# Reciprocals of the softmax sums sent through HBM instead of through TensorE, and the attention loop written out

**Trace summary.** How to read it: one execution, slowest core, us unless ns; L and a number is a source line. 1 busy time by engine, 2 the same in 40 slices (tenths; PEclk the granted TensorE clock), 3 DMA queues, 4 the chain that set the end, 5 groups by cost and what they waited for, 6 DMA issues and landing times.

```text
span 1816.9 us, 28033 instructions
## 1 busy us (share of the span) xinstructions
PE 1683.9 (93%) x8519; PEld 1011.6 (56%) x8521; DVE 1078.9 (59%) x2980; ACT 908.6 (50%) x2193; POOL 171.0 (9%) x278
## 2 busy tenths in 40 slices
PE   5879997799999999899999998999999999999996
PEld 2468885455555555455555554555555555555565
DVE  7763333566666666467666665666666656566652
ACT  2213332466464646374746473647473737474731
POOL 5024432010100010000100010001000000000000
PEclk8759998799999999999999999999999999999998
DMA  7724443010000010100000101001001000000000
GB/s 232 279 61 143 128 124 102 29 48 1 27 10 1 1 61 10 37 1 16 21 1 1 53 19 37 1 5 32 1 1 47 1 24 1 1 1 1 1 24 12
DMA packets 59078, 72.31 MB, mean 40 GB/s; under 512 B 16628, under 2 KB 44872, under 8 KB 58808
## 3 DMA queue, kind: packets, MB, share of 16 engines
q1 hardware_dynamic: 50088, 58.77, 9.8%
q0 software_dynamic: 5344, 10.72, 2.4%
q10 hardware_dynamic: 3504, 1.06, 0.2%
HBM read 50.61 MB, written 19.92 MB: 39 GB/s over the span
## 4 chain that ended last, share of the span: by engine, by line
PE 73%; DVE 5%; issue 3%; ACT 3%; DMA 0%; POOL 0%; ACTq 0%; DVEq 0%; POOLq 0%
PE pj L1523 18%; PE pj L1611 17%; PE pj L1617 8%; PE pj L1589 6%; PE sp L1547 5%; PE ob L1572 5%; PE sp L1557 4%; PE pj L1531 3%; PE pj L1513 1%; PE pj L1581 1%; DVE ssum L1806 1%; DVE direct L1816 1%; PE pj L1595 1%; PE pj L1599 1%; PE pj L1623 1%
## 5 line engine op out<-in xcount | busy, mean ns | idle before, releaser
L1523 PE MATMUL pj<-wqkv,xT 128*128 128x512 f32 x768 | 348.4, 604 | 6.1 <-issue 5.5
L1611 PE MATMUL pj<-xsq,w 128*128 128x512 f32 (+3 forms) x748 | 325.2, 579 | 7.0 <-DVE hid L1890 4.5
L1692 ACT ACTIVATE prob<-prob,nm 128x256 f32<-128x256 f32 (+1 forms) x512 | 239.2, 469 | 65.9 <-DVE nm L1829 65.7
L1523 PEld LDWEIGHTS pj<-wqkv,xT 128*128 128x128 f32 x768 | 146.3, 194 | 179.7 <-issue 179.7
L1829 DVE CUSTOM_DVE_ANT_0 prob<-sp,mask 128x256 f32<-128x256 f32 (+1 forms) x512 | 167.9, 384 | 112.5 <-issue 112.5
L1611 PEld LDWEIGHTS pj<-xsq,w 128*128 128x128 f32 (+1 forms) x748 | 135.4, 191 | 137.0 <-issue 128.1
L1557 PEld LDWEIGHTS sp<-ident,prob 128*128 128x128 f32 x896 | 107.7, 142 | 91.7 <-issue 71.0
L1572 PE MATMUL ob<-pT,vv 128*64 128x128 f32 x1792 | 120.6, 280 | 28.0 <-DVE pT L1425 21.7
L1617 PE MATMUL pj<-hid,w 128*128 128x512 f32 (+3 forms) x340 | 140.5, 568 | 1.2 <-DVE hid L1890 1.2
L1557 PE MATMUL sp<-ident,prob 128*128 128x128 f32 x896 | 128.9, 276 | 12.4 <-ACT prob L1692 12.2
L1795 DVE TENSOR_TENSOR direct<-qkraw,tabs 128x1024 f32<-128x1024 f32 x64 | 78.3, 1223 | 90.9 <-ACT qkraw L1663 90.9
(11 more groups left out here) (301 smaller groups left out, 2268.5 us busy)
## 6 DMA issues: line engine op xcount, KB each, us to landing
w1x<-w_folded SPq DMA_DIRECT2D x72, 128.0 KB, 2.6
slots_y<-yt SPq DMA_DIRECT2D x36, 256.0 KB, 2.2
x1tok<-in_x_dram SPq DMA_DIRECT2D x10, 512.0 KB, 4.3
w1m<-in_L_ffn_w_dram SPq DMA_DIRECT2D x8, 512.0 KB, 6.8
w2m<-in_L_ffn_w_dram SPq DMA_DIRECT2D x8, 512.0 KB, 8.8
x_after_moe<-x1tok SPq DMA_DIRECT2D x8, 512.0 KB
x1out<-x_after_moe SPq DMA_DIRECT2D x8, 512.0 KB, 3.5
out_dram<-x1out SPq DMA_DIRECT2D x7, 512.0 KB, 2.9
```

Of the source, the lines that this page charges most:

```text
L1523: mm = pe.matmul(o[:, :], xs(s, c, w * P, P), wqkv[:, l, c, k * INNER:(k + 1) * INNER], start=(c == 0), stop=(c == DC - 1))
L1611: mm = pe.matmul(o[0:P if j == NJ - 1 else HJ[j], 0:tn], cols, h[:, c, t0:t1], start=(c == 0), stop=(c == DC - 1))
L1692: ins = a.activation(prob[:, g % 4, hh, 0:n], prob[:, g % 4, hh, 0:n], ACT.Exp, bias=nm[:, g % 4, hh:hh + 1], scale=-1.0, accum_out=rs[:, ...
```

**Timings so far.**

| what | value |
|---|---|
| time, median of three (lowest to highest) | 1814.92 us (1814.35 to 1815.34) |
| span of the profiled execution | 1816.9 us |
| TensorE (PE) busy, matmuls | 1683.9 us, 93% |
| VectorE (DVE) busy | 1078.9 us, 59% |
| ScalarE (ACT) busy | 908.6 us, 50% |
| TensorE's share of the chain that ended last | 73% |
| in each 180 us from 440 to 1700 us: PE / DVE / ACT busy | 172.6 to 175.4 / 108.1 to 116.8 / 94.4 to 103.5 us |
| granted TensorE clock in the same stretches | 0.98 to 1.00 of full speed |
| waits of TensorE for "issue" ahead of the projection (L1523) | 5.5 us in 2 waits, longest 2.8 us |
| ScalarE's copy of the spread reciprocals (L1703) | 64 times, median 574 ns |
| last window: widening copy starts (426 to 429 ns long) / multiply by the reciprocals starts | 1756.3 us / 1759.5 us |

**Task.**

```python
def _layer(x, wqkv, qs, ksc, wo, lg, lb, w1, b1, w2, b2):
    h = shift_token(x)
    q, k, v = jnp.split(h @ wqkv, 3, axis=-1)        # 8 heads of 64
    q = l2norm(q) * qs
    k = l2norm(k) * ksc
    q, k = rotary_xpos(q, k)
    o = local_attention(q, k, v)                     # windows of 128 tokens
    x = x + o.reshape(b, n, INNER) @ wo
    h = shift_token(x)
    h = layernorm(h) * lg + lb
    a, g = jnp.split(h @ w1 + b1, 2, axis=-1)
    return x + (a * jax.nn.gelu(g)) @ w2 + b2

def local_attention(q, k, v):
    ...
    sim = jnp.einsum('bhwid,bhwjd->bhwij', bq, bk)   # own window and the one before
    sim = jnp.where(mask, -jnp.finfo(sim.dtype).max, sim)
    attn = jax.nn.softmax(sim, axis=-1)
    return jnp.einsum('bhwij,bhwjd->bhwid', attn, bv)
```

**Patch.** VectorE writes the reciprocals into the first 8 of 32 columns and transposes them in blocks of 32 by 32, so each block of 32 tokens has its 8 heads on 8 partitions. SyncE stores the four blocks to a small tensor in HBM and reads it back twice, once for each half of the partitions, each row spread over 64 partitions, into the tile that `fin` multiplies by. The transposes on TensorE, their use of a projection bank and ScalarE's copy are gone; the order of the steps is otherwise kept, with `spread` where `turn_r` stood. Since the number of bank uses in a trip of the loop is then no multiple of three, the loop is written out as three copies of its body, and banks are counted through them.

```diff
-            rr = sb("rr", [P, H])
+            rr = sb("rr", [P, Q])
+            rrT = sb("rrT", [P, 2, Q])
-            rr_wide = sb("rr_wide", [P, H, DH])
+    rrT_d = nc.dram_tensor("reciprocals", [2, H, P], F32, kind="Internal").ap()
...
+            def ring(u, i):
+
+                n = i * USE + u
+                return n % NP, n // NP
...
             def walk(eng, one, later):
                 for st in own_order(first, later):
                     one(st, 0)
-                with eng.Fori(0, ITER - 1) as i:
+                for i in range(ITER - 1):
                     for st in own_order(body, later):
                         one(st, i)
...
+                        elif st["kind"] == "rr":
+                            win = st["win"]
+                            sp.wait_ge(inverted, at(win, i, WIN, 2, 2))
+                            for b in range(P // Q):
+                                sp.dma_start(rrT_d[win % 2, :, b * Q:(b + 1) * Q], rrT[b * Q:b * Q + H, win % 2, :]
+                                             ).then_inc(rr_stored, 16)
+                        elif st["kind"] == "spread":
+                            win = st["win"]
+                            sp.wait_ge(rr_stored, at(win, i, WIN, 16 * (P // Q), 16 * (P // Q)))
+                            wait(sp, o_ready, at(win, i, WIN))
+                            rows_ = rrT_d[win % 2].rearrange("(c a) t -> a c t", a=2)
+                            for par in range(2):
+                                sp.dma_start(rb[par * DH:(par + 1) * DH, :, :],
+                                             rows_[par].partition_broadcast(DH)).then_inc(rb_in, 16)
...
-                        elif kind == "turn_r":
-                            pe.wait_ge(inverted, at(st["win"], i, WIN, 2, 2))
-                            o = bank(u, i)
-                            for c in range(IC):
-                                mm = pe.transpose(o[:, c * P:(c + 1) * P],
-                                                  rr_wide[:, 2 * c:2 * c + 2, :].rearrange("p h d -> p (h d)"),
-                                                  ident[:, :])
-                            mm.then_inc(proj_full, 1)
...
-                        elif kind == "turn_r":
-
-                            wait(a, o_ready, at(st["win"], i, WIN))
-                            o = wait_full(a, u, i)
-                            a.copy(rb[:, :, :], o[:, :].rearrange("p (c t) -> p c t", c=IC)
-                                   ).then_inc(proj_taken[u % NP], 1)
...
                         elif kind == "rr":
                             win = st["win"]
-                            wait(v, o_ready, at(win, i, WIN))
+                            wait(v, rr_stored, at(win, i, WIN, 16 * (P // Q), -16 * (P // Q)))
                             v.wait_ge(exp_done, at(win, i, WIN, 4, 4))
-                            v.reciprocal(rr[:, :], rs[:, win % 2, :]).then_inc(inverted, 1)
+                            v.reciprocal(rr[:, 0:H], rs[:, win % 2, :]).then_inc(inverted, 1)
                             v.wait_ge(inverted, at(win, i, WIN, 2, 1))
-                            v.tensor_copy(rr_wide[:, :, :], rr[:, :].unsqueeze(2).to_broadcast([P, H, DH])
-                                          ).then_inc(inverted, 1)
+                            v.transpose(rrT[:, win % 2, :], rr[:, :]).then_inc(inverted, 1)
                         elif kind == "fin":
                             win = st["win"]
-                            wait_taken(v, st["turn_r_use"], i)
+                            v.wait_ge(rb_in, at(win, i, WIN, 32, 32))
                             v.wait_ge(pv_done, at(win, i, WIN, 4, 4))
```

More of the change, by code:

```diff
@@ L84 @@
 ORDERS = [line.split() for line in """
[L85 to L88, removed]
+    qkv rope score:0 score:1 square_sum rr norm turn_p:0 turn_p:1 turn_p:2 turn_p:3 turn spread pv:0 pv:1 fin
+    score:0 score:1 qkv turn_p:0 rope rr turn_p:1 square_sum norm spread turn_p:2 turn_p:3 turn pv:0 pv:1
+    score:0 fin' score:1 qkv rr turn_p:0 rope turn_p:1 square_sum turn_p:2 spread turn_p:3 norm pv:0 turn pv:1 fin
+    score:0 score:1 turn_p:0 rr qkv turn_p:1 rope square_sum turn_p:2 turn_p:3 spread pv:0 norm pv:1 turn fin
 """.strip().split("\n")]
@@ L208, in head_of @@
     return 4 * (g // 2) + g % 2 + 2 * hh
-USES = dict(qkv=3, turn=2, turn_r=1, wo=1, mean=1, var=1, gate=1, value=1, down=1, load=DC, rotate=DC, lead=1, lead_rot=1, out=NW)
+USES = dict(qkv=3, turn=2, wo=1, mean=1, var=1, gate=1, value=1, down=1, load=DC, rotate=DC, lead=1, lead_rot=1, out=NW)
 def number(steps, c):
@@ L221, in number @@
         st["use"] = c.take("use", len(st["wins"]) if kind == "out" else USES.get(kind, 0))
-        if kind in ("qkv", "rope", "square_sum", "norm", "turn", "turn_r", "rr", "fin"):
+        if kind in ("qkv", "rope", "square_sum", "norm", "turn", "spread", "rr", "fin"):
             st["win"] = c.take("win_" + kind, 1)
@@ L237, in number @@
         st["outs"] = c.take("outs", kind == "out" and st["wins"][-1] == NW - 1)
-        for what in ("qkv", "turn", "turn_r", "wo", "gate", "value", "load", "lead"):
+        for what in ("qkv", "turn", "wo", "gate", "value", "load", "lead"):
             st[what + "_use"] = c.n.get("last_" + what)
@@ L270, in schedule @@
     per = {k: c.n[k] - start.get(k, 0) for k in c.n if not k.startswith("last_")}
-    for what in ("qkv", "turn", "turn_r"):
+    for what in ("qkv", "turn"):
         assert c.n["last_" + what] - start["last_" + what] == per["use"], what
@@ L287, in build @@
     assert per["pick"] == LOADS
-    assert USE % NP == 0 and WIN % 4 == 0 and GRP % 4 == 0
+    assert WIN % 4 == 0 and GRP % 4 == 0
     ITER = B // 2
@@ L1371, in build @@
             inverted = sem("inverted")
+            rr_stored = sem("rr_stored")
+            rr_cleared = sem("rr_cleared")
+            rb_in = sem("rb_in")
             o_ready = sem("o_ready")
@@ L1395, in wait, with taken @@
                     eng.wait_ge(s, value)
+            def ring(u, i):
+                n = i * USE + u
+                return n % NP, n // NP
+            def taken(u, i):
+                return proj_taken[ring(u, i)[0]]
             def wait_taken(eng, u, i):
-                eng.wait_ge(proj_taken[u % NP], at(u // NP, i, USE // NP, 1, 1))
+                k, before = ring(u, i)
+                eng.wait_ge(proj_taken[k], before + 1)
             def wait_full(eng, u, i):
                 eng.wait_ge(proj_full, at(u, i, USE, 1, 1))
-                return pj[u % NP]
+                return pj[ring(u, i)[0]]
             def xs(s, c, t0=0, n=T):
@@ L1462, in _ @@
                         one(st, 0, fetch_first=st["kind"] == "pick" and st["pick"] == 0)
-                    with sp.Fori(0, ITER - 1) as i:
+                    for i in range(ITER - 1):
                         wait_full(sp, body[0]["use"] - 1, i)
@@ L1476, in bank @@
                     def bank(u, i):
-                        wait(pe, proj_taken[u % NP], at(u // NP, i, USE // NP))
-                        return pj[u % NP]
+                        k, before = ring(u, i)
+                        wait(pe, proj_taken[k], before)
+                        return pj[k]
                     def one(st, i):
@@ L1622, in one @@
                                     r = slice(c * HJ[-1], (c + 1) * HJ[-1])
-                                    pe.matmul(pj[(u + 1 - DC + c) % NP][:, 0:tn], w2[r, l, NJ - 1, c * P:(c + 1) * P],
+                                    pe.matmul(pj[ring(u + 1 - DC + c, i)[0]][:, 0:tn], w2[r, l, NJ - 1, c * P:(c + 1) * P],
                                               hid[r, NJ - 1, t0:t1], start=False, stop=True).then_inc(proj_full, 1)
@@ L1648, in one @@
                                 dst = x1T[:, c, :] if kind == "load" else xT[s][:, c, 1:T + 1]
-                                a.copy(dst, o[:, :]).then_inc(proj_taken[(u + c) % NP], 1)
+                                a.copy(dst, o[:, :]).then_inc(taken(u + c, i), 1)
                         elif kind in ("lead", "lead_rot"):
@@ L1652, in one @@
                             dst = x1T[:, :, w * P:(w + 1) * P] if kind == "lead" else xT[s][:, :, 1 + w * P:1 + (w + 1) * P]
-                            a.copy(dst, o[:, 0:D].rearrange("p (c t) -> p c t", c=DC)).then_inc(proj_taken[u % NP], 1)
+                            a.copy(dst, o[:, 0:D].rearrange("p (c t) -> p c t", c=DC)).then_inc(taken(u, i), 1)
                         elif kind == "qkv":
@@ L1662, in one @@
                                 dst = raw[:, st["win"] % 2, k, :] if k < 2 else vv[:, st["win"] % 4, :]
-                                a.copy(dst, o[:, :]).then_inc(proj_taken[(u + k) % NP], 1)
+                                a.copy(dst, o[:, :]).then_inc(taken(u + k, i), 1)
                             wait(a, summed, at(st["win"], i, WIN))
@@ L1683, in one @@
                                 a.copy(dst, o[:, :].rearrange("p (c t) -> p c t", c=IC)
```

(20 more changed lines are left out.)

**Forecast.** TensorE was taken to bound the attention part, busy 172 to 175 of every 180 us. 1814.9 - 28.2 (transposes) - 5.5 (issue waits) + 3 (last window) + 8 (allowance) gave about 1792 us, range 1776 to 1815.

**Outcome.** The kernel now needs 0.72% less time.

The changed kernel takes 1801.93 us (median of 4 runs, 1800.33 to 1803.33) against 1814.63 us for the kernel before in the same runs (1813.89 to 1815.34): ratio 0.9928, 95% interval 0.9915 to 0.9941, so 12.7 us or 0.7% faster. A run's time lies about 2 us above its span (1800.33 us for a span of 1798.6). The profiled execution of before (span 1816.9 us) was thus some 4 us longer than its timed runs, and that of after (span 1798.6 us) was the shortest of its own; differences of single traces are therefore read by stage, and the whole by the ratio.

A forecast was written before the change was run, and what follows sets the result against it.

The forecast's parts named there:

- TensorE bounds the attention, so each removed group of transposes saves its 0.44 us, 64 times: 28.2 us.: Attention windows: four transposes per window leave TensorE, letting the next group start 0.44 us earlier; 64 windows, 28.2 us saved.
- VectorE and ScalarE are not on the path.: Attention: ScalarE loses a copy, VectorE swaps a 0.43 us widening copy for a small transpose; neither counted in the time.
- Writing out the loop saves the 5.5 us of waiting for issue.: Ahead of the query/key/value product: writing the loop out should remove 5.5 us in which TensorE waits for issue.
- The trip through HBM takes 5 to 6 us and is hidden; about 3 us are lost in the last window.: Each window: stores and two reads fit in the tightest full window's 8.0 us; last window has only 2.8 us.
- The forecast's way to a slower kernel: Six transfers queued on SyncE take 12 us, VectorE stands 4 us in 16 tight windows: 1845 us; slower had chance 0.15.
- 8 us for time that turns into waits.: Whole kernel: allowance of some 8 us for the thin last section and TensorE time freed but turned into waits.

**Why the prediction was right in direction and high in size.**

The forecast was 1792 us, 22.6 us faster, in a range of 1776 to 1815 us; measured were 1801.93 us, 12.7 us faster.

*TensorE bounds the attention, so each removed group of transposes saves its 0.44 us, 64 times: 28.2 us.* This is the term that was mis-sized. A section (one sequence and one layer, four windows) lost 1.76 us of TensorE work. Against the kernel with the loop written out and nothing else it became 0.75 us shorter (88.18 to 87.43 us; the longer sections, which also load or store a sequence, 93.26 to 92.50). Over 16 sections that is about 12 us of 28.2. An engine at 96% busy still has its waits in fixed places, and three of the four groups stood in front of one:

- In the fourth window the output product waits for ScalarE's copies of the transposed probabilities, in line behind the squares of the next projection; the transposes of the reciprocals were done meanwhile and cost nothing. With the loop written out, the distance from the transposes of the probabilities to that product is 2.38 us with them and 2.38 us without; the wait alone grew, from 0.46 to 0.90 us. Four transposes put back there took no time at all (section lengths equal to 0.01 us, ratio 0.9920 against 0.9928).
- In the first window TensorE comes to wait 0.24 us for VectorE's sum of squares; 0.12 us were kept.
- In the third window TensorE comes to VectorE's last product for the hidden layer 0.06 us after its end, where it came 0.36 us after it before; about 0.20 us were kept. Transposes put back in the first and the third window cost 0.33 us a section.
- In the second window no wait follows. Put back there alone, the transposes cost their full 0.43 us a section.

*VectorE and ScalarE are not on the path.* This missed at those three windows: their chains, not TensorE, set when the next product can begin. VectorE's 0.21 us transpose in place of the 0.43 us copy gained nothing at the first of them: its sum of squares starts 12.51 us behind the start of the section in both kernels.

*Writing out the loop saves the 5.5 us of waiting for issue.* Right in size, partly by luck: with the loop written out and nothing else the kernel took 1809.26 us against 1817.02 (ratio 0.9968, or 5.8 us). It is the balance of more than the wait. In the traces the two sections that held a boundary took 99.18 and 97.50 us where their like took 93.08, together 10.5 us: 2.83 and 2.68 us of waiting, and then TensorE at half its full clock (the projection behind took 8.36 and 6.83 us instead of 5.3). Of this, 2.0 us came back as sections 0.11 to 0.18 us longer, and 2.5 us as falls of the clock and smaller waits elsewhere.

*The trip through HBM takes 5 to 6 us and is hidden; about 3 us are lost in the last window.* The trip was rightly judged: about 6.4 us, waited for once, 3.54 us by VectorE. The 3 us were not lost, though: TensorE's groups behind the last output product follow each other at 10.30 us after and 10.31 us before, and the output projection that needs VectorE's result starts about 17 us after it is done. The forecast's way to a slower kernel, six transfers taking 12 us, did not come about.

*8 us for time that turns into waits.* Right in kind, but too little, and not only waits: some 16 of the 28.2 us went into waits, and falls of the granted clock came on top. Over 14 sections (from the first output projection of one to that of the fifteenth) the traces of the runs add up so; "clean" is the length of as many sections without a fall of the clock, and "filled" means that four transposes of an unused matrix were put back on TensorE in that window of each section:

| kernel | 14 sections, us | clean, us | loop boundaries, us | falls of the clock and rest, us |
|---|---|---|---|---|
| before | 1275.3 | 1263.0 | 10.5 | 1.8 |
| loop written out alone | 1269.3 | 1265.0 | | 4.3 |
| changed | 1263.2 | 1254.4 | | 8.7 |
| changed, fourth window filled | 1261.0 | 1254.4 | | 6.6 |
| changed, second window filled | 1273.9 | 1260.5 (short ones reckoned as 87.43 + 0.43) | | 13.4 |
| changed, first and third filled | 1262.5 | 1259.1 | | 3.4 |

From before to changed that is -8.6 for shorter sections, -10.5 for the loop boundaries and +6.9 for falls of the clock and the rest: -12.2 us. The profiled spans lie 18.3 us apart; the other 6.1 us are ahead of these sections (3.4) and behind them (2.7), and the profile of before was a longer execution than the timed ones. That 12.2 us are so near the timed 12.7 is thus partly chance. A fall looks like this in the windows of after, TensorE alone: a fourth window where the clock fell, and another, behind the same waits, where it didn't (PEclk 0.50 is 1.2 GHz, 1.00 is 2.4 GHz):

```profile
568.00:570.00 2.00, 1.41 (x16) 0.70 0.03 8
570.00:572.00 2.00, 2.00 (x12) 0.50 0.00 0
572.00:574.00 2.00, 2.00 (x7) 0.95 0.00 0
...
1291.00:1293.00 2.00, 1.09 (x16) 1.00 0.00 0
1293.00:1295.00 2.00, 1.79 (x10) 1.00 0.00 0
```

TensorE is at work all through the slow stretch, and the section is 1.1 to 1.3 us longer for it. The Trainium skill, page "TensorE: Matmul & The Clock Gate", section "Part 1: The HAM clock gate (the "warmup" mystery)", says that the clock has two levels, set by how busy the array was of late, and that the moment of change varies from run to run; the rows agree on the levels, and runs of one kernel spread with their mean granted clock (the fourth window filled: 1799.97 us at 0.963, 1805.97 us at 0.959).

The main cause of the outcome, then: of the 12.7 us about 5.8 come from the written-out loop, and the rest, about 7, from the rerouting. It took 28.2 us of work from TensorE and shortened the sections by only about 12 us, because three of the four groups of transposes in a section had stood ahead of TensorE's waits; falls of the clock took back about 4 us more (8.7 us in the changed kernel's trace, 4.3 us, small waits included, with the loop alone). How much of the clock's share belongs to the change stays open: falls came in 7 of 14 sections of the changed kernel's trace and in 3 with the loop alone, but in 5, 11 and 3 with the fourth window, the second, and the first and third filled, not in the order of the length of the wait.

**What to carry to other kernels.**

Work taken from the bounding engine is worth its time only where the engine doesn't reach a wait soon after. Go to each place of the removed work in the timeline and follow it to the next wait on another engine's chain: if that wait ends by a chain that doesn't hang on the removed work, the gain there is at most the time by which the engine used to come late to it (here 0.00, 0.12 and about 0.20 us of 0.44). This loop of three long trips had a price at each turn, the wait for issue and what the clock lost behind it, that could be read in the section at the boundary; writing it out gained 5.8 us without any other change.

**What the runs showed of the hardware that was not expected.**

- Behind the two waits of a fourth window (0.41 to 0.90 us and 1.45 us) the granted clock fell to half in some sections and not in others of the same kernel: in 1 of the 12 sections of before that hold no loop boundary, and in 3, 7, 5, 11 and 3 of 14 in the other kernels of the table, in its order. With the second window filled all eight short sections had one. Where it fell, it fell within 0.5 us of the start of the matmuls behind the second of the two waits. What selects the sections was not tested.
- Written out, the loop's sections got 0.11 to 0.18 us longer (88.07 to 88.18 us, 93.08 to 93.26 us) with the same work, at the places named with that run; the cause was not looked for.
- The 512 KB loads of the sequences landed in 6.6 us in place of 4.3 us once the small transfers shared SyncE's queue (4.4 us with the loop alone written out, 6.8 to 7.9 us in the three kernels with filler).
- At the turns of the loop, waits of 2.83 and 2.68 us of TensorE went with four transfers on the instruction queues each, and both were gone when the loop was written out.
